# Where the value cache's 32 split chunks are slotted between key, value and query tiles

## The chip, the core and the metric

The program runs on one core of one Trainium2 chip. The engines are named as in the profile: PE (TensorE, matmuls and transposes), DVE (VectorE), ACT (ScalarE), POOL (GpSimd) and SP (SyncE, which only issues transfers here). Each engine runs its own instruction list strictly in order and waits on semaphores that the others raise; ACT too issues transfers from its list. The metric is the device time of one execution in microseconds, lower is better.

## The reference, cut to what matters

The block is: a session encoder and a convolutional state-space layer, then paged attention, then a small gated feed-forward part, all on 32 x 32 tokens of width 512. The change concerns what is done ahead of attention:

```python
q = jnp.einsum('bsd,ed->bse', x, Wq).reshape(bsz, seqlen, HQ, D)      # 1024 x 4096
k = jnp.einsum('bsd,ed->bse', x, Wk).reshape(bsz, seqlen, HK, D)      # 1024 x 1024
v = jnp.einsum('bsd,ed->bse', x, Wv).reshape(bsz, seqlen, HK, D)      # 1024 x 1024
q = _rmsnorm(q, q_norm_w);  k = _rmsnorm(k, k_norm_w)
q = _rope(q, pos);          k = _rope(k, pos)
kc = k_cache[block_table].reshape(bsz, L, HK, D)
vc = v_cache[block_table].reshape(bsz, L, HK, D)                      # v_cache is (64, 32, 8, 128) float32
...
probs = jax.nn.softmax(scores, axis=-1)
o = jnp.einsum('bhqk,bkhd->bqhd', probs, v_all)
```

## The kernel before, in words

Float32 products are made of float16 pairs: each operand is cut into a high half and a low half (value minus high half), and three float16 matmuls replace one float32 matmul. The value cache needs this cut too. It is 64 x 32 rows of 1024 numbers, worked off in 32 **chunks** of 128 rows x 512 columns. A chunk c goes through five steps on three queues:

1. `cache_load(c)` (L920, ACT issues it, 256 KB) brings it to one of four landing buffers `vland`; it first waits until the low half of chunk c - 4 is made.
2. `cache_high(c)` (L930, ACT) writes the float16 high half to one of three buffers `vcut`; it first waits for the load and, on `s_vout`, until the store of chunk c - 3 has landed.
3. `cache_low(c)` (L651, POOL) writes the low half.
4. `cache_store(c)` (L925, ACT issues it, 256 KB) writes both to the scratch array `vc_s`; it first waits for the low half of c.
5. Attention later gathers pages from `vc_s`.

On ACT all of these come out of one call: `cache_high(c)` does step 2 for c, then `cache_load(c + 3)`, then `cache_store(c - 1)`. Both of the last two wait for the low half of chunk c - 1.

The **key and value phase** makes 16 key tiles and 16 value tiles (128 tokens x 512 columns each) in the fixed order `KV_ORDER`: k0 k1 k2, then v0 k3 v1 k4 ... v4 k7, then v5 v6 v7, k8 k9 k10, v8 k11 ... v12 k15, v13 v14 v15. PE projects a tile with 12 matmuls (L1838). For a key tile ACT then squares it (`squares`, L901 and L903) and takes a root (L908), DVE rotates it (`rotate`, L1404 and L1407), POOL adds the two rotated parts (L664) and, one key tile later, scales it (`scale_key`, L658); PE turns the heads of key n - 2 (four transposes, L1852) right after it has projected key n, ACT and DVE cut the turned tile (L913, L1420). For a value tile ACT and DVE cut it straight from its bank (L943, L1425). In three places, and once more before the queries, both ACT and DVE also cut the next weights (`split_weights`, L816 and L1259). PE may project into one of four banks only after the tile that used it has been read.

The **query turns** are four rounds of 16 query tiles: project (L1838), `squares`, `rotate`, add on POOL (L685), turn two tiles later (L1852), cut by ACT (L986) and DVE (L1469). In turns 1 and 2 ACT and POOL also cut pages of the key cache, into the memory in which the chunk buffers lay; so after turn 0 ACT waits until all chunk stores have landed (`s_vout`) before it issues the first page loads (L977).

The chunks are interleaved by hand, with the same rule on ACT and POOL: in the key and value phase one chunk behind each value tile and each even key tile (24 chunks), in turn 0 one behind each even query tile (8 chunks). The lines on ACT that decide it (POOL has the same two conditions):

```python
                if kind == "v" or n % 2 == 0:
                    cache_high(chunk)
...
                    if isinstance(i, int) and i == 0 and n % 2 == 0:
                        cache_high(KTILES + VTILES // 2 + n // 2)
```

Of the kernel before, what the change touches and what calls it, by code (L numbers as in the profile page):

```python
# [85 lines left out]
KTILES, VTILES, QTILES = 16, 16, 16  # L86
# [28 lines left out]
def encoder_attention_memory(nc, t):  # L115
    with ExitStack() as ctx:
# [485 lines left out]
        def _(pool):  # L602
# [46 lines left out]
            def cache_low(c):  # L649
                pool.wait_ge(s_vch, c + 1)  # L650
                pool.tensor_tensor(vcut[c % OUT16][:, 1, :], vland[c % LAND], vcut[c % OUT16][:, 0, :],  # L651
                                   ALU.subtract).then_inc(s_vcl, 1)

            def scale_key(n):
                pool.wait_ge(s_kr2, n + 1)
                pool.wait_ge(s_add, n + 1)
                x = heads(ab[:, n % 4, 0, :])
                pool.tensor_tensor(x, x, bc(kms[:, n, :], 2, [P, REP, D]), ALU.mult).then_inc(s_kn, 1)  # L658

            chunk = 0  # L660
            for kind, n in KV_ORDER:
                if kind == "k":
                    pool.wait_ge(s_ab, n + 1)
                    pool.tensor_tensor(ab[:, n % 4, 0, :], ab[:, n % 4, 0, :], ab[:, n % 4, 1, :], ALU.add).then_inc(s_add, 1)  # L664
                    if n >= 1:
                        scale_key(n - 1)
                elif n == 13:
                    scale_key(KTILES - 1)
                if kind == "v" or n % 2 == 0:
                    cache_low(chunk)  # L670
                    chunk += 1

# [9 lines left out]
            def pool_queries(i, pages=False):  # L682
                for n in range(QTILES):
                    pool.wait_ge(s_ab, KTILES + QTILES * i + n + 1)
                    pool.tensor_tensor(ab[:, n % 4, 0, :], ab[:, n % 4, 0, :], ab[:, n % 4, 1, :], ALU.add).then_inc(s_add, 1)  # L685
                    if pages:
# [1 line left out]
                        pool.wait_ge(s_kh, pc + 1)  # L688
                        pool.tensor_tensor(K16[:, ds(2 * pc, 2), 1, :], vo[:, n % 4, :].rearrange("p (a n) -> p a n", a=2),
                                           K16[:, ds(2 * pc, 2), 0, :], ALU.subtract).then_inc(s_kl, 1)  # L690
                    if isinstance(i, int) and i == 0 and n % 2 == 0:
                        cache_low(KTILES + VTILES // 2 + n // 2)
                    if isinstance(i, int) and i == QTURNS - 1:
                        if n == 0:

# [11 lines left out]
            with pool.Fori(1, 3) as i:  # L707
                pool_queries(i, pages=True)
# [55 lines left out]
        def _(act):  # L764
# [181 lines left out]
            for kind, n in KV_ORDER:  # L946
# [11 lines left out]
                else:  # L958
# [4 lines left out]
                        split_weights(2, 0)  # L963
                    elif n == 7:
                        split_weights(3, 1)
                if kind == "v" or n % 2 == 0:
                    cache_high(chunk)
                    chunk += 1
            for n in range(KTILES - 2, KTILES):
# [23 lines left out]
            def act_queries(i, pages=False):  # L993
# [3 lines left out]
                for n in range(QTILES):  # L997
# [12 lines left out]
                    if pages:  # L1010
# [3 lines left out]
                                       ACT.Copy).then_inc(s_kh, 1)  # L1014
                        if n + 3 < QTILES:
                            load_pages(pc + 3, n + 3)
                    if isinstance(i, int) and i == 0 and n % 2 == 0:
                        cache_high(KTILES + VTILES // 2 + n // 2)

                    if isinstance(i, int) and i == QTURNS - 1 and n == WTILES + 1:  # L1020
                        act.wait_ge(s_kst, 32)
# [1147 lines left out]
```

## Time and profile before

| | us |
|---|---|
| median of three runs | 1234.57 |
| lowest, highest | 1231.37, 1249.32 |
| the profiled execution, its own time | 1234.12 |
| its span in the trace | 1232.3 |
| PE busy | 1182.5 (96%) |
| DVE, ACT, POOL busy | 855.9, 733.2, 660.1 (69%, 59%, 54%) |
| key and value phase | 172 to 277 |
| query turn 0 | 277 to 330 |
| query turns 1 to 3 | 330 to 482 |
| attention and what follows | 482 to 1232 |

The busy time of PE overstates its work, because matmuls are pipelined and their ends are modelled; what tells is where PE stood idle and for whom. On the chain that ended last, PE holds 79% and POOL 7%, of which L651, the low half of the chunks, is 2%.

### The profile page before, as it was taken

Reading aid. Unit: us, or ns where it says so; the run is one execution under the profiler, and the core shown is the slowest. Engines: PE = TensorE matmul, PEld = TensorE weight load, DVE = VectorE, ACT = ScalarE, POOL = GpSimd, SP = SyncE. Lnnn points to the kernel's source line nnn. Section 1 sums busy time; section 2 is a strip of 40 time slices with the busy share of each in tenths; the row PEclk is TensorE's granted clock in tenths of the full one; section 3 lists DMA queues with packets and bytes.
Section 4 is the critical chain, followed back from the end, with each engine's and each line's share of the span. In section 5 each row is a group of like instructions: output and inputs, shape, how many; then the busy total and the mean of one; then the engine's idle time right before and its main releaser. Section 6 shows DMA issues by size and latency. Waiting matters only on the chain.

```text
span 1232.3 us, 32671 instructions
## 1 busy us (share of the span) xinstructions
PE 1182.5 (96%) x9575; PEld 768.7 (62%) x9575; DVE 855.9 (69%) x1896; ACT 733.2 (59%) x1691; POOL 660.1 (54%) x1097
## 2 busy tenths in 40 slices
PE   9999979889999996999999999999999989999998
PEld 3456644444555553788888888888888874444444
DVE  5486964557788887888888888888888865242237
ACT  3464554555666654777777777777777764131222
POOL 5300056675588846777777777777778730000020
PEclk9899899999999998999999999999999999999999
DMA  6200035578586635777777777777777879734001
GB/s 187 91 1 1 0 103 179 174 240 295 179 246 211 184 115 148 197 216 209 209 208 209 213 212 203 217 209 210 207 209 207 217 202 306 210 107 139 1 1 69
DMA packets 153309, 207.55 MB, mean 168 GB/s; under 512 B 16673, under 2 KB 107169, under 8 KB 152994
## 3 DMA queue, kind: packets, MB, share of 16 engines
q1 hardware_dynamic: 134706, 180.96, 52.5%
q10 hardware_dynamic: 18544, 25.86, 6.4%
q8 instruction: 30, 0.49, 0.2%
q14 instruction: 29, 0.24, 0.1%
HBM read 154.33 MB, written 52.43 MB: 168 GB/s over the span
## 4 chain that ended last, share of the span: by engine, by line
PE 79%; POOL 7%; issue 5%; DVE 5%; ACT 2%; SPq 1%; POOLq 1%; DMA 1%; ACTq 0%; DVEq 0%
PE psum L1995 14%; PE psum L1944 13%; PE psum L1915 13%; PE psum L1838 11%; PE psum L1929 9%; PE psum L1947 2%; POOL KT L651 2%; PE psum L1852 2%; PE psum L1927 2%; POOL ab L664 1%; PE psum L1674 1%; PE psum L1666 1%; POOL ab L658 1%; PE psum L1917 1%; POOL x L648 1%
## 5 line engine op out<-in xcount | busy, mean ns | idle before, releaser
L1838 PE MATMUL psum<-w,x 128*128 128x512 f16 x1152 | 262.4, 380 | 3.7 <-POOL x L648 1.8
L1508 DVE CUSTOM_DVE_ANT_0 prob<-psum,mask,nrow 128x544 f32<-128x544 f32 x256 | 199.3, 779 | 89.8 <-PE psum L1917 87.0
L715 POOL TENSOR_SCALAR prob<-prob,ri 128x544 f32<-128x544 f32 x256 | 184.6, 721 | 107.4 <-DVE ri L1515 98.6
L1915 PE MATMUL psum<-kring,q 128*128 128x512 f16 x768 | 223.4, 381 | 6.2 <-DVE mx L1508 3.2
L1054 ACT ACTIVATE phi<-psum 128x512 f16<-128x512 f32 (+1 forms) x256 | 166.0, 649 | 105.9 <-PE psum L1929 105.8
L1944 PE MATMUL psum<-phi,vring 128*128 128x128 f16 x2048 | 206.7, 219 | 1.7 <-DVE plo L1521 1.7
L1521 DVE TENSOR_TENSOR plo<-psum,phi 128x512 f16<-128x512 f32 (+1 forms) x256 | 193.6, 757 | 13.1 <-ACT phi L1054 4.8
L1046 ACT ACTIVATE prob<-prob,mx 128x544 f32<-128x544 f32 x256 | 191.7, 749 | 12.7 <-DVE mx L1508 6.1
L680 POOL COPY kring<-KT 128x256 f32 x512 | 188.2, 399 | 14.4 <-issue 6.9
L1838 PEld LDWEIGHTS psum<-w,x 128*128 128x128 f16 x1152 | 112.9, 98 | 123.9 <-issue 6.1
L1944 PE MATMUL psum<-plo,vring 128*128 128x128 f16 x1024 | 184.7, 219 | 0.0
L1995 PE MATMUL psum<-wo,o 128*128 128x512 f16 x768 | 168.5, 381 | 2.7 <-DVE o L1564 2.7
L1944 PEld LDWEIGHTS psum<-phi,vring 128*128 128x128 f16 x2048 | 168.1, 98 | 1.9 <-ACT phi L1054 1.9
L1929 PE MATMUL psum<-pkb,prob 128*128 128x128 f32 x1024 | 158.8, 278 | 1.0 <-POOL prob L715 1.0
L1917 PE MATMUL psum<-kring,q 128*128 128x32 f16 x768 | 137.3, 179 | 0.0
L1995 PEld LDWEIGHTS psum<-wo,o 128*128 128x128 f16 x768 | 75.4, 98 | 93.1 <-issue 5.0
L1929 PEld LDWEIGHTS psum<-pkb,prob 128*128 128x128 f32 x1024 | 114.5, 142 | 16.4 <-POOL prob L715 1.6
L1915 PEld LDWEIGHTS psum<-kring,q 128*128 128x128 f16 x768 | 75.2, 98 | 70.3 <-issue 4.1
L685 POOL TENSOR_TENSOR ab<-ab 128x512 f32<-128x512 f32 x64 | 81.2, 1270 | 55.7 <-DVE ab L1407 54.7
L760 POOL TENSOR_TENSOR x2T<-x2T,hT 128x4096 f32<-128x4096 f32 x1 | 8.8, 8820 | 182.8 <-DVE hT L1576 182.8
L1944 PEld LDWEIGHTS psum<-plo,vring 128*128 128x128 f16 x1024 | 100.2, 98 | 1.4
L1404 DVE TENSOR_TENSOR ab<-psum,tabs 128x512 f32<-128x512 f32 x80 | 55.1, 689 | 64.8 <-ACT vo L903 32.7
(287 smaller groups left out, 1900.0 us busy)
## 6 DMA issues: line engine op xcount, KB each, us to landing
vring<-vc_s SPq DMA_DIRECT2D x512, 128.0 KB, 3.0
q_s<-stage SPq DMA_DIRECT2D x16, 1024.0 KB, 5.5
o_s<-oring SPq DMA_DIRECT2D x32, 512.0 KB, 2.6
q<-q_s SPq DMA_DIRECT2D x31, 512.0 KB, 3.2
oland<-o_s SPq DMA_DIRECT2D x8, 1792.0 KB, 11.6
KT<-in_vc ACTq DMA_DIRECT2D x32, 256.0 KB, 3.3
vc_s<-KT ACTq DMA_DIRECT2D x32, 256.0 KB, 3.6
wland<-in_wqT SPq DMA_DIRECT2D x8, 1024.0 KB, 8.7
```

The costliest lines, as they stand in the source:

```text
L680: pool.tensor_copy(kring[:, par, n, :], KT[:, ds(page * (HK * S), HK * S)]).then_inc(s_kc, 1)
L715: pool.tensor_scalar(prob[:, slot, :], prob[:, slot, :], ri[:, slot:slot + 1], PSCALE, ALU.mult, ALU.mult).then_inc(s_pn, 1)
L1046: act.activation(prob[:, slot, :], prob[:, slot, :], ACT.Exp, bias=mx[:, slot:slot + 1], scale=-1.0, accum_out=rs[:, slot:slot + 1]).then_ ...
L1054: act.activation(phi[:, half, LC * u:LC * u + LC + P * u], turned(u), ACT.Copy).then_inc(s_ph, 1)
L1508: dve.tensor_tensor_reduce(out=prob[:, slot, :], in0=score(k), in1=mask[:, k // 8 % 2, :], scale=nrow[:, k // 8 % 2, group(k):group(k) + 1 ...
L1521: dve.tensor_tensor(plo[:, half, at], turned(u), phi[:, half, at], ALU.subtract).then_inc(s_pl, 1)
L1838: mm = pe.matmul(out, lhsT=lhsT, rhs=rhs, start=(k == 0 and a + b == 0), stop=(k == KC - 1 and a == 1))
L1915: pe.matmul(s[:, 0:LC].rearrange("p (a c) -> p a c", c=S), lhsT=q, rhs=kring16[:, par, 0:NPP, l, S * g:S * g + S], start=m == 0, stop=m == 2)
L1917: mm = pe.matmul(s[:, LC:LK], lhsT=q, rhs=kring16[:, par, NPP, l, S * g:S * g + S], start=m == 0, stop=m == 2)
L1929: mm = pe.transpose(bank(4 + u)[:, P * c:P * c + P], prob[:, slot, P * c:P * c + P], G("ident"))
L1944: pe.matmul(o, lhsT=vring[:, par, c, l, D * g:D * g + D], rhs=part[:, half, at], start=(c == 0 and l == 0 and part is phi), stop=False)
L1995: mm = pe.matmul(bank(m), lhsT=o16[:, par, a, r, P * m:P * m + P], rhs=wo16[:, par, b, r, :], start=first and par + r + n == 0, stop=last ...
```

## The change

Two lines are changed on each of ACT and POOL. The even key tiles no longer carry a chunk, the value tiles still do, and in turn 0 every query tile carries one: 16 chunks in the key and value phase and 16 in turn 0, in place of 24 and 8. The number of chunks, their buffers, their transfers and everything on PE, DVE and SP are as before.

```diff
@@ POOL, key and value phase
-                if kind == "v" or n % 2 == 0:
+                if kind == "v":
                     cache_low(chunk)
                     chunk += 1
@@ POOL, pool_queries
-                    if isinstance(i, int) and i == 0 and n % 2 == 0:
-                        cache_low(KTILES + VTILES // 2 + n // 2)
+                    if isinstance(i, int) and i == 0:
+                        cache_low(VTILES + n)
@@ ACT, key and value phase
-                if kind == "v" or n % 2 == 0:
+                if kind == "v":
                     cache_high(chunk)
                     chunk += 1
@@ ACT, act_queries
-                    if isinstance(i, int) and i == 0 and n % 2 == 0:
-                        cache_high(KTILES + VTILES // 2 + n // 2)
+                    if isinstance(i, int) and i == 0:
+                        cache_high(VTILES + n)
```

On POOL at the start of the key and value phase, from the last splitting of x (L648) on, there stood before (L664 adds, L651 low half of a chunk, L658 scales):

```order
L648 TENSOR_TENSOR x<-x2T,x 128x512 x8
L664 TENSOR_TENSOR ab<-ab 128x512
L651 TENSOR_TENSOR KT<-KT 128x512
L664 TENSOR_TENSOR ab<-ab 128x512
L658 TENSOR_TENSOR ab<-ab,kms 128x512
L664 TENSOR_TENSOR ab<-ab 128x512
L658 TENSOR_TENSOR ab<-ab,kms 128x512
L651 TENSOR_TENSOR KT<-KT 128x512 x2
```

and now:

```order
L648 TENSOR_TENSOR x<-x2T,x 128x512 x8
L664 TENSOR_TENSOR ab<-ab 128x512 x2
L658 TENSOR_TENSOR ab<-ab,kms 128x512
L664 TENSOR_TENSOR ab<-ab 128x512
L658 TENSOR_TENSOR ab<-ab,kms 128x512
L651 TENSOR_TENSOR KT<-KT 128x512
```

The chunk between the first two adds is gone, and so is the second of the pair behind the second scaling: a chunk now stands only behind v0, v1 and so on.

On ACT at the end of the stretch of key tiles, around k14, v12 and k15 (L943 is the cut of v12, the L901 behind it begins k15), there stood before:

```order
L913 ACTIVATE stage<-psum 128x4x128
L930 ACTIVATE KT<-KT 128x512
L920 DMA KT<-in_vc 128x512
L925 DMA vc_s<-KT 256x1x512
L943 ACTIVATE KT<-psum 128x512
L930 ACTIVATE KT<-KT 128x512
L920 DMA KT<-in_vc 128x512
L925 DMA vc_s<-KT 256x1x512
L901 ACTIVATE vo,kms<-psum 128x128 x2
```

and now:

```order
L913 ACTIVATE stage<-psum 128x4x128
L943 ACTIVATE KT<-psum 128x512
L930 ACTIVATE KT<-KT 128x512
L920 DMA KT<-in_vc 128x512
L925 DMA vc_s<-KT 256x1x512
L901 ACTIVATE vo,kms<-psum 128x128 x2
```

The load and the store that stand in front of L901 now wait for a low half that has two tiles' time instead of one.

On ACT in turn 0, query tiles 1 to 3 (L901 begins a tile, L986 cuts a turned one), there stood before:

```order
L901 ACTIVATE stage,qss<-psum 128x128 x2
L903 ACTIVATE stage<-psum 128x256
L901 ACTIVATE stage,qss<-psum 128x128 x2
L903 ACTIVATE stage<-psum 128x256
L986 ACTIVATE stage<-psum 128x4x128
L930 ACTIVATE KT<-KT 128x512
L920 DMA KT<-in_vc 128x512
L925 DMA vc_s<-KT 256x1x512
L901 ACTIVATE stage,qss<-psum 128x128 x2
```

and now:

```order
L901 ACTIVATE stage,qss<-psum 128x128 x2
L903 ACTIVATE stage<-psum 128x256
L930 ACTIVATE KT<-KT 128x512
L920 DMA KT<-in_vc 128x512
L925 DMA vc_s<-KT 256x1x512
L901 ACTIVATE stage,qss<-psum 128x128 x2
L903 ACTIVATE stage<-psum 128x256
L986 ACTIVATE stage<-psum 128x4x128
L930 ACTIVATE KT<-KT 128x512
L920 DMA KT<-in_vc 128x512
L925 DMA vc_s<-KT 256x1x512
L901 ACTIVATE stage,qss<-psum 128x128 x2
```

Between any two tiles' squares there is now a cut, a load and a store with their waits. At the end of turn 0 the last chunk stands behind query tile 15, where it stood behind tile 14.

## Rows read from the trace of the kernel before

**Rows 1.** Windows: stretch, length, busy us (count) by engine, PEclk, DMA share, GB/s
```profile
172.00:277.00 105.00, 92.63 (x449) 45.25 (x450) 55.93 (x114) 51.33 (x154) 74.10 (x61) 0.98 0.60 194
277.00:297.00 20.00, 18.74 (x94) 9.38 (x95) 14.18 (x27) 11.78 (x40) 10.00 (x9) 1.00 1.04 350
297.00:330.00 33.00, 33.00 (x176) 17.96 (x175) 26.74 (x56) 18.14 (x66) 19.71 (x17) 1.00 0.63 193
```

**Rows 2.** Timeline of PE: start, length, instruction, count, idle before it
```profile
183.13 0.66 PE L1852 MATMUL psum<-pkb,ab 128*128 128x128 f32 x4 [3.05 <-POOL ab L658]
...
230.17 1.11 PE L1852 MATMUL psum<-pkb,ab 128*128 128x128 f32 x4 [4.40 <-POOL ab L658]
231.07 3.81 PE L1838 MATMUL psum<-w,x 128*128 128x512 f16 x12
...
246.42 0.65 PE L1852 MATMUL psum<-pkb,ab 128*128 128x128 f32 x4 [0.31 <-POOL ab L658]
...
271.43 0.66 PE L1852 MATMUL psum<-pkb,ab 128*128 128x128 f32 x4 [2.33 <-POOL ab L658]
...
276.95 7.93 PE L1838 MATMUL psum<-w,x 128*128 128x512 f16 x36 [1.84 <-DVE KT L1425]
286.14 0.66 PE L1852 MATMUL psum<-pkb,ab 128*128 128x128 f32 x4 [1.26 <-POOL ab L685]
...
289.66 2.75 PE L1838 MATMUL psum<-w,x 128*128 128x512 f16 x12
292.25 0.60 PE L1852 MATMUL psum<-pkb,ab 128*128 128x128 f32 x4
...
335.57 0.66 PE L1852 MATMUL psum<-pkb,ab 128*128 128x128 f32 x4 [0.79 <-POOL ab L685]
```

**Rows 3.** Timeline of POOL, the same columns
```profile
179.71 1.15 POOL L651 TENSOR_TENSOR KT<-KT 128x512 f16<-128x512 f32 x1
180.82 1.26 POOL L664 TENSOR_TENSOR ab<-ab 128x512 f32<-128x512 f32 x1
...
262.49 2.27 POOL L651 TENSOR_TENSOR KT<-KT 128x512 f16<-128x512 f32 x2
...
268.30 4.08 POOL L658 TENSOR_TENSOR ab<-ab,kms 128x512 f32<-128x512 f32 x2
...
286.05 1.16 POOL L651 TENSOR_TENSOR KT<-KT 128x512 f16<-128x512 f32 x1
...
328.11 1.27 POOL L685 TENSOR_TENSOR ab<-ab 128x512 f32<-128x512 f32 x1 [0.64 <-DVE ab L1407]
```

**Rows 4.** Timeline of ACT and of its transfers' issue (ACTq), the same columns
```profile
263.68 0.34 ACTq L920 DMA_DIRECT2D KT<-in_vc  x1
...
264.70 0.28 ACT L901 ACTIVATE vo<-psum 128x128 f32<-128x128 f32 x1 [2.65 <-issue]
...
285.16 0.28 ACT L901 ACTIVATE stage<-psum 128x128 f32<-128x128 f32 x1 [1.17 <-DVE qss L1411]
...
327.50 0.54 ACTq L925 DMA_DIRECT2D vc_s<-KT  x1
330.30 1.49 ACTq L977 DMA_DIRECT2D vo<-in_kcT  x3
331.88 0.28 ACT L901 ACTIVATE stage<-psum 128x128 f32<-128x128 f32 x1 [4.76 <-PE psum L1838]
```

**Rows 5.** Transfers issued from 172 to 270: KB each, median us to landing
```profile
vc_s<-KT ACTq DMA_DIRECT2D x21, 256.0 KB, 3.3
```

**Rows 6.** The same from 277 to 297
```profile
vc_s<-KT ACTq DMA_DIRECT2D x4, 256.0 KB, 7.5
```

**Rows 7.** The same from 297 to 330
```profile
vc_s<-KT ACTq DMA_DIRECT2D x6, 256.0 KB, 5.2
```

**Rows 8.** Line L925, the chunk stores: issue to landing
```profile
DMA to landing us min/median/max: 2.7/3.6/8.7
```

**Rows 9.** Line L930, the high halves: ns min/median/max, first and last start
```profile
L930 ACT ACTIVATE KT<-KT x32: 619/628/684, 175.7 to 324.0; 128x512 f16<-128x512 f32 x32
```

## The prediction

> **What bounds the kernel now.** I read the busy time by stretch first, to see which engine each stage rests on [rows 1]. In the key and value phase PE is busy for 92.6 of 105 us, POOL for 74.1, ACT for 51.3; in turn 0 (277 to 330) PE is busy for 51.7 of 53, POOL for 29.7, ACT for 29.9. So PE sets the pace in both, and another engine counts only where PE waits. The timeline of PE shows those places [rows 2]. Two query tiles, from the transposes at 286.14 to those at 292.25, take 6.11 us, of which 0.05 is the first transposes' start after idling: 3.03 a tile, 2.59 of it (289.66 to 292.25) in the 12 matmuls. The waits are 3.05 us at 180.1 to 183.1, two of 0.3 (one of them at 246.4), 4.40 before 230.17, 2.33 before 271.43, 1.84 before 276.95, 1.26 before 286.14 and 0.79 before 335.57. That is 14.3 us: more than this cannot be won in this part of the program, and no later stage is touched by the change.
>
> **The key and value phase: what goes.** Eight chunks leave it, on ACT 8 cuts, 8 loads and 8 stores, on POOL 8 low halves. I price each wait by what stands in front of it.
>
> - First wait, 3.05. POOL does chunk 0 at 179.71 between two adds, and the second add starts at 180.82 [rows 3]. It could follow the first add at about 179.87, since the rotated tile is there about then. Gain 0.95.
> - The two waits of 0.3, and 2.33 before 271.43. Here ACT begins k15 at 264.70 after 2.65 us without work of its own; just ahead of it the load of 263.68 could only be issued then [rows 4], because the low half that it waits for is the first of a pair that POOL starts at 262.49 and ends at 263.6 [rows 3]. With a chunk only behind value tiles that low half is done a tile earlier, so L901 starts when PE is done with k15, near 263.5: 1.2 us sooner. The add, the weight split and the scaling behind it (a pair with 4.08 us [rows 3], held up while DVE splits weights) all move with it. Gain 1.2 at 271.43, and the two 0.3 vanish: 0.6. The same head start exists at other odd keys, where PE doesn't wait and it buys nothing.
> - 1.84 before 276.95: PE waits for the cut of v15, which ACT began 0.7 late behind its load and store. With the scaling 1.2 earlier that delay goes. Gain 0.7.
> - 4.40 before 230.17 stays. It comes from v5, v6 and v7, whose chunks remain, between two weight splits; the removed chunk of k8 stands behind it. After it PE is slow for a while: the transposes take 1.11 instead of 0.66 and the 12 matmuls 3.81 instead of 2.75 [rows 2], 1.5 us in all, with a mean granted clock of 0.98 in this stretch against 1.00 elsewhere [rows 1]. That stays as well.
>
> Sum 3.45 us. From below 2 (if the chain at k15 is caught up by the weight split), from above 4.7 (all five but for 4.40, and more of the first).
>
> **Turn 0: what comes.** Eight more cuts on ACT (0.63 each [rows 9]) and eight more low halves on POOL (1.16 [rows 3]): ACT goes from 29.9 to about 35 of 53 us, POOL from 29.7 to 39. By busy time both are hidden under PE's 51.7. The waits aren't so sure, and there are two.
>
> The first is the wait for the low half. On ACT the load and the store of tile n + 1 now stand in front of the squares of tile n + 2, and wait for the low half made behind the add of tile n. From the squares of a tile to its transposes it takes 335.57 - 331.88 = 3.69 [rows 2, 4], 1.16 more to the low half, and about 0.9 to issue a load and a store: 5.75 us for two tiles, where PE takes 6.06. That holds, but with 0.15 us to spare per tile, so a delay is hardly ever made good. And there is one at the start: the low half behind tile 0 ends at 287.2 [rows 3], so the squares of tile 2 start at 288.2 or later instead of 285.16 [rows 4]. PE wants tile 2 turned at 292.25, so 288.6 is the latest for its squares. The slack is used up from tile 2 on.
>
> The second is the wait for the store. `cache_high(c + 1)` waits until the store of c - 2 has landed, and only behind it is the store of c issued. With L from issue to landing, two tiles need L + 0.5 us. Against PE's 6.06 this decides at L = 5.6. Before, a chunk came every second tile, and L could be twice that. Stores landed in 3.3 us in the key and value phase [rows 5], but in 7.5 from 277 to 297 [rows 6], where the transfer engines are full (share 1.04, 350 GB/s [rows 1]) with the key stores and the next weights, and in 5.2 from 297 to 330 [rows 7]; the slowest took 8.7 [rows 8]. The change adds 8 x 0.52 MB = 4.2 MB to turn 0's 20 x 350 + 33 x 193 = 13.4 MB. 17.6 MB in 53 us is 332 GB/s, close to the 350 of the full stretch. So landings can't be quicker than now. I take 8 us for the full stretch, which three more chunks lengthen from 297 to about 301, and 6 behind it. At 8 a tile takes 4.25, so 1.2 more than PE, for tiles 3 to 6: 4.9 us, less 0.5 of slack. At 6 it takes 3.25, 0.2 more for some five of the nine tiles behind: 1. **Turn 0 costs 5.4.** From below 0 (landing under 5.6 throughout), from above 12 (8 us for ten tiles).
>
> The Trainium skill gives a reason for less ("DMA: Bandwidth & Descriptors", section "Queues, rings and completion order"): each transfer engine serves the queues that have work in turn, packet by packet, so ACT's small transfers don't stand behind SP's large ones. By that rule ACT's queue would have half of the 350 GB/s while SP's is full; with the 2.7 of the quickest landing [rows 8], of which 0.26 / 0.35 = 0.7 is moving, a load and a store of one tile would land within an estimated 2.0 + 0.52 / 0.175 = 5.0 us, turn 0 would cost nothing, and the sum would be 1233.7. The trace doesn't agree: 7.5 in the full stretch.
>
> **The end of turn 0.** The last chunk moves from tile 14 to tile 15. Before, its store was issued at 327.50, the page loads at 330.30 once it had landed, the squares of the next tile at 331.88, and PE waited 0.79 for their transposes [rows 2, 4]. Now the low half follows the add of tile 15, which starts at 328.11 [rows 3]: 328.11 + 1.25 + 1.15 = 330.5 for the store's issue. Everything behind it, PE's transposes too, is 3.0 us later. Nothing hides it, since PE waited there already. If PE's idle time of then 3.8 us slows its clock, as 4.40 did and 3.05 did not [rows 2], up to 1.5 more; I leave that out of the sum. If SP's stores still fill the engines, the last store lands 1 to 2 us later than in the 2.8 of now.
>
> **Sum.** - 3.45 + 5.4 + 3.0 = + 4.95 on the profiled execution's own 1234.12 (span 1232.3 and 1.8 around it): 1239.1. The median of the three runs, 1234.57, is 0.5 above that execution, which changes nothing.
>
> **Rivals.**
> - *The stores land in time.* ACT's landings stay below 5.6 us, as in the key and value phase; turn 0 costs 0 and the sum is - 3.45 + 3.0 = - 0.5: 1233.7. For it: only the first 20 us are full now. Against: 7.5 in the full stretch and 5.2 behind it [rows 6, 7], with half the chunks. The Trainium skill's rule above, on the same page and section, would end here.
> - *Transfers bound all of turn 0.* Landing stays at 8 us for 16 tiles: 16 x 1.2 = 19 in place of 5.4, and the sum is 1252.7. For it: 332 of 350 GB/s. Against: a slower ACT also asks for less, so the queue drains.
> - *Faster: the wait of 4.40 goes too.* If the 1.2 us that PE and ACT arrive sooner shift the low half of v5's chunk ahead of DVE's weight split rather than under it, PE's wait falls by up to 2 us and its clock never drops (1.5). With turn 0 at 0 that gives 1233.7 - 3.5 = 1230.2. It decides at about 0.6 us of shift between the two. Against: all that stands there starts from the same tile v5, so it moves together.
> - *Nothing moves.* Also about 1234, since the chunks are the same in number; the end of turn 0 alone contradicts it.
>
> **How the numbers follow.** Forecast (turn 0 costs 1 to 12, the sum 1235 to 1246): 0.6. Stores in time: 0.2. All of turn 0 bound: 0.12. Faster: 0.08. The range of 8 in 10 takes in the second case, most of the first and part of the third: 1231 to 1249. Two per cent are 24.7 us, about what a measurement of this kernel can tell from no change; the faster case is 4 us away and only the far end of the third, with the clock's 1.5 and a late last store, comes near. So 0.01 faster, 0.96 same, 0.03 slower.
>
> **What would show it.** PE's first wait near 2.1 instead of 3.05; none at the places of 0.3; about 1.1 before k14's transposes and 4.4 still there before k7's. PE's turn 0 starts 3 to 4 us sooner than 276.95. In turn 0 PE waits of 1 to 3 us at tiles 3 to 7, with L930 on ACT released by a chunk store that took 7 us or more, and a window of that turn above 300 GB/s. At its end an idle time of PE of 3 to 5 us instead of 0.79. The forecast is wrong if PE runs through turn 0 without waits, or if the last store doesn't hold up the page loads; it is wrong in size if landings stay near 5 or near 8 all through.

## The result, and the profile after

| | before | after |
|---|---|---|
| median | 1234.57 us | 1240.17 us |
| lowest to highest | 1231.09 to 1249.32 | 1239.25 to 1241.35 |
| the profiled execution, its own time | 1234.12 | 1241.35 |
| its span | 1232.3 | 1239.6 |
| ratio after / before, 95% interval | | 1.0056 (1.003 to 1.0081) |

The change costs 5.6 us by the medians. The interval leaves out "no change": by it the cost is 3.7 to 10 us, under 1%. The profiled execution after is 7.3 us longer in its span than the one before. Where this lies is read from the timeline of PE. After, with start, length, instruction, count and the idle time before it:

```profile
169.23 7.93 PE L1838 MATMUL psum<-w,x 128*128 128x512 f16 x36 [1.84 <-POOL x L648]
179.28 0.66 PE L1852 MATMUL psum<-pkb,ab 128*128 128x128 f32 x4 [2.12 <-POOL ab L658]
...
225.81 0.66 PE L1852 MATMUL psum<-pkb,ab 128*128 128x128 f32 x4 [4.40 <-POOL ab L658]
...
265.60 0.66 PE L1852 MATMUL psum<-pkb,ab 128*128 128x128 f32 x4 [1.15 <-POOL ab L658]
...
271.09 7.93 PE L1838 MATMUL psum<-w,x 128*128 128x512 f16 x36 [1.81 <-DVE KT L1425]
280.26 0.66 PE L1852 MATMUL psum<-pkb,ab 128*128 128x128 f32 x4 [1.24 <-POOL ab L685]
...
295.78 0.65 PE L1852 MATMUL psum<-pkb,ab 128*128 128x128 f32 x4 [2.78 <-POOL ab L685]
...
315.20 0.66 PE L1852 MATMUL psum<-pkb,ab 128*128 128x128 f32 x4 [1.04 <-POOL ab L685]
...
327.83 0.66 PE L1852 MATMUL psum<-pkb,ab 128*128 128x128 f32 x4 [2.85 <-POOL ab L685]
328.33 4.44 PE L1838 MATMUL psum<-w,x 128*128 128x512 f16 x12
...
342.11 0.66 PE L1852 MATMUL psum<-pkb,ab 128*128 128x128 f32 x4 [3.29 <-POOL ab L685]
342.61 4.44 PE L1838 MATMUL psum<-w,x 128*128 128x512 f16 x12
```

Two rows of before that [rows 2] did not need, the start of the key and value phase and a wait in turn 1:

```profile
172.16 7.93 PE L1838 MATMUL psum<-w,x 128*128 128x512 f16 x36 [1.85 <-POOL x L648]
...
342.68 0.66 PE L1852 MATMUL psum<-pkb,ab 128*128 128x128 f32 x4 [0.83 <-POOL ab L685]
```

Against [rows 2]: the first wait of the key and value phase is 2.12 instead of 3.05, both waits of 0.3 are gone, 4.40 is unchanged, 2.33 has become 1.15, and 1.84 is 1.81. From 172.16 to 276.95 the phase took 104.79 us before, from 169.23 to 271.09 it takes 101.86: 2.9 gained. From there to the transposes of the first tile of turn 1 it is 58.62 before (276.95 to 335.57) and 71.02 after (271.09 to 342.11): 12.4 lost. Two tiles later the difference is 13.1, since PE is at 4.44 instead of 2.75 us for 12 matmuls once more, and before had a wait of 0.83 there. From that point to the first scores of attention it is 134.85 before and 134.80 after. So the change's own sum in these two executions is 13.1 - 2.9 = 10.2 us. The span shows 7.3, because the execution after reached 169.23 where the other reached 172.16, for a reason that isn't the change (last section): a kernel with before's whole key and value phase, the first experiment below, reached it at 169.21.

Windows of after, with the columns of [rows 1]:

```profile
169.00:271.00 102.00, 92.37 (x448) 45.20 (x448) 56.31 (x114) 47.37 (x146) 65.19 (x53) 0.98 0.48 158
271.00:291.00 20.00, 18.48 (x92) 9.19 (x93) 11.28 (x21) 9.04 (x28) 9.09 (x8) 1.00 1.04 350
291.00:310.00 19.00, 16.22 (x86) 8.53 (x84) 13.58 (x31) 13.58 (x44) 13.91 (x12) 1.00 0.72 228
310.00:324.00 14.00, 12.69 (x67) 6.44 (x65) 9.29 (x16) 6.17 (x22) 9.64 (x8) 1.00 0.87 259
324.00:338.00 14.00, 11.15 (x50) 5.39 (x49) 6.73 (x15) 5.60 (x21) 8.05 (x7) 0.88 0.62 190
```

In these lines the columns behind the length are PE, its weight loads, DVE, ACT and POOL, then the granted clock (1.00 is full speed), the share of the transfer engines and GB/s. No engine is busy throughout turn 0, not even PE: at its end 11.2 of 14 us, with a mean granted clock of 0.88. The transfer engines are full (1.04) in the first 20 us only, as before.

ACT in the same execution, its cuts of chunks (L930), its squares (L901) and the transfers that it issues. Around tiles 3 and 4, around tiles 12 and 13, and at the end of the turn:

```profile
281.72 1.21 ACTq L925 DMA_DIRECT2D vc_s<-KT  x1
...
291.05 0.63 ACT L930 ACTIVATE KT<-KT 128x512 f16<-128x512 f32 x1 [4.38 <-DMA vc_s<-KT]
...
292.10 0.28 ACT L901 ACTIVATE stage<-psum 128x128 f32<-128x128 f32 x1 [0.42 <-issue]
...
323.10 0.63 ACT L930 ACTIVATE KT<-KT 128x512 f16<-128x512 f32 x1 [4.24 <-DMA vc_s<-KT]
...
324.15 0.28 ACT L901 ACTIVATE stage<-psum 128x128 f32<-128x128 f32 x1 [0.42 <-issue]
...
331.26 3.61 ACTq L925 DMA_DIRECT2D vc_s<-KT  x2
336.84 1.50 ACTq L977 DMA_DIRECT2D vo<-in_kcT  x3
338.43 0.28 ACT L901 ACTIVATE stage<-psum 128x128 f32<-128x128 f32 x1 [6.96 <-issue]
```

The store issued at 281.72 landed 9.2 us later, at 290.9, and the cut three chunks on had stood waiting for it for 4.4 us. The squares of tile 4 are behind that cut, and PE can transpose tile 4 only 3.68 us after them (295.78 - 292.10, against 3.69 before), 2.78 us after PE itself was ready. The same happens once more: 323.10, 324.15, 327.83. At the end the page loads go out at 336.84, when the last store has landed, and PE gets its transposes at 342.11.

The landing of the chunk stores of after, issued from 271 to 291:

```profile
vc_s<-KT ACTq DMA_DIRECT2D x4, 256.0 KB, 7.7
```

and from 310 to 324, beside the weights of turn 1:

```profile
wland<-in_wqT SPq DMA_DIRECT2D x1, 1024.0 KB, 12.2
vc_s<-KT ACTq DMA_DIRECT2D x3, 256.0 KB, 7.7
```

### The profile page after: what moved, and what is told of

Read it like the earlier page. It is cut to its first block, busy times and chain, and to the rows that moved or that the text cites. A ratio compares the mean times of both kernels' runs of the same rounds, so it can differ in the third digit from the quotient of the medians.

```text
span 1239.6 us, 32671 instructions
## 1 busy us (share of the span) xinstructions
PE 1185.1 (96%) x9575; PEld 769.2 (62%) x9575; DVE 856.2 (69%) x1896; ACT 733.8 (59%) x1691; POOL 662.0 (53%) x1097
## 4 chain that ended last, share of the span: by engine, by line
PE 78%; POOL 6%; DVE 5%; issue 4%; ACT 3%; DMA 2%; ACTq 1%; POOLq 1%; DVEq 0%
PE psum L1915 14%; PE psum L1944 14%; PE psum L1995 14%; PE psum L1838 11%; PE psum L1929 9%; PE psum L1947 2%; DMA vc_s<-KT 2%; POOL KT L651 2%; PE psum L1852 2%; PE psum L1927 2%; PE psum L1674 1%; PE psum L1666 1%; POOL ab L664 1%; PE psum L1917 1%; POOL x L648 1%
## 5 line engine op out<-in xcount | busy, mean ns | idle before, releaser
L1838 PE MATMUL psum<-w,x 128*128 128x512 f16 x1152 | 266.4, 384 | 3.7 <-POOL x L648 1.8
L1046 ACT ACTIVATE prob<-prob,mx 128x544 f32<-128x544 f32 x256 | 191.7, 749 | 13.1 <-DVE mx L1508 6.5
L680 POOL COPY kring<-KT 128x256 f32 x512 | 188.2, 399 | 14.3 <-issue 6.8
```

The lines of the kernel that those rows point to most:

```text
L680: pool.tensor_copy(kring[:, par, n, :], KT[:, ds(page * (HK * S), HK * S)]).then_inc(s_kc, 1)
L1046: act.activation(prob[:, slot, :], prob[:, slot, :], ACT.Exp, bias=mx[:, slot:slot + 1], scale=-1.0, accum_out=rs[:, slot:slot + 1]).then_ ...
L1838: mm = pe.matmul(out, lhsT=lhsT, rhs=rhs, start=(k == 0 and a + b == 0), stop=(k == KC - 1 and a == 1))
```

## The experiments

Each kernel was timed beside the kernel before on the same chip, and gives a ratio to it. Beside the ratio stands what the profiled execution of each shows on PE's timeline: the key and value phase, the stretch from query tile 0 to the first transposes of turn 1, and the two tiles behind them.

| kernel | median us | ratio to before (95%) | key phase | turn 0 and its end | next two tiles |
|---|---|---|---|---|---|
| before | | | 104.79 | 58.62 | 7.11 |
| after | 1240.17 | 1.0056 (1.003 to 1.0081) | 101.86 | 71.02 | 7.80 |
| after_again | 1241.81 | 1.0073 (1.0039 to 1.0106) | 103.48 | 70.49 | 7.79 |
| e2_turn_part | 1246.07 | 1.0087 (1.0057 to 1.0116) | 108.87 | 68.60 | 7.63 |
| e3_six_out | 1238.39 | 1.0017 (1.0 to 1.0034) | 103.38 | 64.79 | 8.94 |
| e12_two_out | 1264.14 | 1.0261 (1.023 to 1.0293) | 103.52 | 85.81 | 8.63 |
| e5_loose | 1231.52 | 0.9971 (0.9951 to 0.9991) | 99.77 | 61.57 | 7.63 |
| e4_wait_later | 1239.96 | 1.0036 (1.0016 to 1.0055) | 103.56 | 67.62 | 7.75 |
| e10_end_free | 1235.25 | 1.0016 (0.999 to 1.0042) | 101.90 | 64.97 | 7.73 |
| e7_before_later | 1231.21 | 0.9964 (0.9945 to 0.9984) | 104.77 | 57.67 | 6.29 |
| e1_spread | 1238.85 | 1.0039 (1.0021 to 1.0056) | 103.41 | 57.69 | 7.14 |
| e6_all_loose | 1225.32 | 0.9916 (0.9884 to 0.9947) | 99.76 | 57.63 | 7.58 |
| e11_before_all_loose | 1226.37 | 0.9936 (0.9915 to 0.9958) | 102.24 | 57.83 | 6.37 |

The last three columns are of one execution each, and one thing in them comes and goes from one execution to the next: the slow stretch of PE behind a wait. Behind the first wait of the key phase it is 1.7 us long in seven of the nine traces with the new placement (not in after and e10_end_free), and 2.9 us long in two of the four with the old one (e2_turn_part and e11_before_all_loose, but not before and e7_before_later). So a difference of 1.7 or 2.9 us in the key phase column may be this alone. It may also be one reason why most kernels look worse against before by the three columns than by their ratios, by 2 to 5 us; that isn't shown.

**The turn 0 part alone.** Before's key phase, and 16 chunks in turn 0, the last eight of them the first eight once more:

```diff
-CHUNKS = 32
+CHUNKS = 40
         def cache_rows(c):
+            c %= 32
@@ ACT, and the same with cache_low on POOL
-                    if isinstance(i, int) and i == 0 and n % 2 == 0:
-                        cache_high(KTILES + VTILES // 2 + n // 2)
+                    if isinstance(i, int) and i == 0:
+                        cache_high(KTILES + VTILES // 2 + n)
```

> The turn 0 half of the change alone: the key and value phase of before with its 24 chunks, and a chunk behind each of the 16 query tiles of turn 0. The eight extra chunks repeat the first eight (same rows, same values), so 40 are worked off instead of 32. Theory (the cost sits in turn 0 and at its end, and does not depend on the key phase): from the start of query tile 0's matmuls to the same point of turn 1 PE needs 12 to 13 us more than before, as in the changed kernel, and nothing is given back: 11 to 14 us above before, near 1247. Rival (the two halves depend on each other, because the lighter key phase starts turn 0 with other transfers in flight): less than 8 or more than 16 us above before.

Measured: ratio 1.0087, 10.8 us over before by the medians (1246.07 against 1235.27 for before, timed beside it). Turn 0, its end and the next two tiles take 76.2 us against 65.7 of before, 10.5 more; the profiled execution also needed 4.1 us more in the key phase, though nothing in it differs from before. The trace shows where:

```profile
180.20 1.12 PE L1852 MATMUL psum<-pkb,ab 128*128 128x128 f32 x4 [3.06 <-POOL ab L658]
181.10 7.76 PE L1838 MATMUL psum<-w,x 128*128 128x512 f16 x24
```

Before took 0.66 us for the transposes [rows 2] and, for the matmuls,

```profile
183.62 5.34 PE L1838 MATMUL psum<-w,x 128*128 128x512 f16 x24
```

behind the same wait. That is 2.9 us of slower PE. Behind the wait of 2.33 it is 1.6 us slower as well (1.11 and 3.89 in place of 0.66 and 2.75), behind 4.40 by 0.2, and the wait before query tile 0 is 0.5 shorter. Together 4.1. So the cost of the change sits in turn 0 and its end, and it is there without the lighter key phase. The stretch is 1.5 us short of the 12 expected at least, the time 0.2 short of the 11, and the rival's marks of 8 and 16 are not reached: nothing points to a dependence of the halves.

**Six store buffers.** The changed kernel, with

```diff
-LAND, OUT16 = 4, 3
+LAND, OUT16 = 4, 6
```

and three more semaphores, borrowed from the encoder's gather, that is done by then.

> The changed kernel with six buffers for the cut chunks instead of three, so that the cut of a chunk waits for the store six chunks back. The wait for the low half is untouched. Theory (in turn 0 ACT waits for stores that take 7.5 to 9 us to land): the three waits of ACT's cut for a store, 8.8 us together, are gone, and with them PE's waits of 2.78 and 2.85 us and the slow clock behind the second: 5 to 7.5 us below the changed kernel, 1233 to 1235, at or slightly below before. Rival (the cost of turn 0 is the wait for the low half, which stands in front of each load and store): at most 1.5 us below the changed kernel, 1239 or more.

PE's waits from query tile 0 on, in this kernel (its lines are one further down):

```profile
282.70 0.66 PE L1853 MATMUL psum<-pkb,ab 128*128 128x128 f32 x4 [1.23 <-POOL ab L686]
289.19 0.66 PE L1853 MATMUL psum<-pkb,ab 128*128 128x128 f32 x4 [0.21 <-POOL ab L686]
315.02 0.66 PE L1853 MATMUL psum<-pkb,ab 128*128 128x128 f32 x4 [1.27 <-POOL ab L686]
338.34 1.11 PE L1853 MATMUL psum<-pkb,ab 128*128 128x128 f32 x4 [4.86 <-POOL ab L686]
```

The two waits of 2.8 are gone, and with them every wait of ACT's cut for a store. The stretch is 6.2 us shorter than after's, 5.1 with the two tiles behind it. Part of the gain is taken back at the end of turn 0, where PE now arrives sooner and waits 4.86 instead of 3.29. By the ratios to before the gain is 0.39%, 4.8 us, with intervals that overlap at their ends; by the plain medians, taken at different times, only 1.8. That is short of the 5 to 7.5 expected, and above the rival's 1.5. So the wait for the landing of a store is the larger part of what holds turn 0.

The wait for a low half was left in place, and it isn't free: 0.21 us at tile 2 and a part in the 1.27 at 315.02, which isn't a wait for a store. Ahead of it stand

```profile
310.36 3.02 POOL L652 TENSOR_TENSOR KT<-KT 128x512 f16<-128x512 f32 x1
...
313.41 0.33 ACTq L921 DMA_DIRECT2D KT<-in_vc  x1
```

The low half took 3.02 us beside DVE's weight split (309.80 to 312.37), and the load left as it ended. PE's add at this place comes late by the same weight split. The split is there in before too, without a wait of PE, because ACT is ahead there: the squares of this tile start 5.8 us ahead of its transposes (310.64, 316.46). Here each tile's squares stand behind a load that waits for the low half just made, and they start only 3.6 us before PE is ready (310.15, 313.75). The next kernel but one, in which that wait is loosened too, has no wait here.

**Two store buffers.** The opposite edit, `OUT16 = 2`.

> The changed kernel with two buffers for the cut chunks instead of three: the cut of a chunk waits for the store two chunks back, so one tile needs the landing time and 0.5 us more, instead of two. Theory (turn 0 is paced by landing over buffers): with 8 us in the full stretch and 3.3 to 4 us in quiet ones a tile takes 8.5 and 3.8 to 4.5 us instead of 3.03, so turn 0 grows by another 15 to 30 us; 1255 to 1270. Rival (the landing matters only at the two places where PE waited 2.8 us): 1240 to 1248.

Measured 1264.14 us, 2.6% over before. ACT's cuts of chunks in the middle of turn 0, which all wait for a store now, three in a row:

```profile
293.95 0.63 ACT L930 ACTIVATE KT<-KT 128x512 f16<-128x512 f32 x1 [1.34 <-DMA vc_s<-KT]
...
297.63 0.63 ACT L930 ACTIVATE KT<-KT 128x512 f16<-128x512 f32 x1 [1.25 <-DMA vc_s<-KT]
...
301.28 0.63 ACT L930 ACTIVATE KT<-KT 128x512 f16<-128x512 f32 x1 [1.22 <-DMA vc_s<-KT]
```

They stand 3.68 and 3.65 us apart, a little less than the 3.8 to 4.5 expected. That is the median landing of 3.2 us in this stretch and 0.5 more, and not PE's 3.03. That is the prediction's loop with one tile in it instead of two. Six, three and two buffers give 64.8, 71.0 and 85.8 us for the stretch.

**Both waits of turn 0 loosened.** Six store buffers, five landing buffers, and a store two chunks behind its cut:

```diff
-LAND, OUT16 = 4, 3
+LAND, OUT16 = 5, 6
-                if c >= 1:
-                    cache_store(c - 1)
+                if c >= 2:
+                    cache_store(c - 2)
@@ after turn 0
+            cache_store(CHUNKS - 2)
             cache_store(CHUNKS - 1)
```

> The changed kernel with both waits in turn 0 loosened: six buffers for the cut chunks and five to land in, and a store is issued two chunks behind the cut instead of one, so neither a load nor a store waits for the low half just ahead. The end of turn 0 is as in the changed kernel (two stores are left there). Theory: PE's waits inside turn 0 are gone (from 7.1 us to under 1), the wait at its end stays near 4.9 us with the slow clock behind it, as with six buffers alone: 1 to 2 us below the run with six buffers alone, 5.5 to 8 below the changed kernel. Rival (it is the rate of the transfers that holds turn 0): waits of PE of 3 us or more stay inside it, with ACT waiting for loads.

Transfers issued from 269 to 290 in this kernel:

```profile
vc_s<-KT ACTq DMA_DIRECT2D x7, 256.0 KB, 8.1
KT<-in_vc ACTq DMA_DIRECT2D x6, 256.0 KB, 7.7
```

Stores and loads land as late as ever, and later, but PE has only two waits from tile 0 on, 1.36 at tile 0 and 3.63 at the end of turn 0, and none inside it. So it was never the rate of the transfers, only who stood behind a landing or a low half. The median is 1231.52; by the ratios this is 5.7 us below six buffers alone and 10.5 below the changed kernel (expected were 1 to 2 and 5.5 to 8). Two things are larger than expected: PE's wait at the end is 1.2 us shorter than with six buffers alone, and the key phase is 99.77 us, though with the slow stretch of 1.7 behind its first wait. There PE's wait of 4.40 has become 2.80. In the kernels above ACT's cut of v7 and the weight split behind it wait until POOL is done with v5's low half, which runs beside DVE's weight split: in after, the load behind it leaves at 216.41 and the cut of v7 begins at 217.43, after 2.87 us without work. Here the cut of v7 begins at 217.53 after 1.26 us, though PE reached this part 1.7 us later. With the store and the load a chunk further behind ACT doesn't wait for that low half any more. Which of the two, the fifth landing buffer or the later store, does how much was not tried.

**The end of turn 0: one wait moved.** The changed kernel with

```diff
-            for n in range(OUT16):
-                act.wait_ge(s_vout[n], 16 * ((CHUNKS - n + OUT16 - 1) // OUT16))
-            for i in range(1, 3):
-                act_queries(i, pages=True)
+            act_queries(1, pages=True)
+            for n in range(OUT16):
+                act.wait_ge(s_vout[n], 16 * ((CHUNKS - n + OUT16 - 1) // OUT16))
+            act_queries(2, pages=True)
```

> The changed kernel with one wait moved: ACT waits for the landing of all chunk stores behind turn 1 and not behind turn 0. The pages cut in turn 1 go to the lower half of the key cache's memory, the chunk buffers lie in the upper half. The last store is still issued where it was, and still waits for its low half. Theory (the last store's landing holds up the page loads and with them the first tile of turn 1): ACT's page loads go out 2 us sooner, PE's wait at the end of turn 0 falls from 3.3 to about 1.3 us, and the slow clock behind it (1.7 us) may go too: 2 to 3.7 us below the changed kernel. Rival (the low half of the last chunk, or turn 1's first transposes, hold PE anyway): no difference, within 0.7 us of the changed kernel.

```profile
331.08 3.62 ACTq L925 DMA_DIRECT2D vc_s<-KT  x2
334.93 1.41 ACTq L977 DMA_DIRECT2D vo<-in_kcT  x3
```

ACT's page loads go out 0.2 us behind the end of the last store's issue (331.08 + 3.62 = 334.70), where in after 2.0 lay between (334.87 to 336.84). The stretch with the two tiles behind it is 3.4 us shorter than after's. Of this 1.8 is the moved wait. The other 1.6 is luck: ACT's second wait inside turn 0 was 2.60 in this execution and not 4.24 (3.53 in the second trace of the changed kernel). PE came sooner by as much, so its wait at the end did not fall to the 1.3 expected (3.47). The ratio is 0.2% lower, 2.5 us, which would fit the 2 to 3.7 expected, but the two intervals overlap.

**The same wait moved in the kernel before.**

> The kernel before with the same wait moved behind turn 1. Theory: its page loads go out 2.2 us sooner and PE's wait of 0.79 us at the end of turn 0 goes, with at most the 0.83 behind it: 0.8 to 1.6 us below before, hardly to be told from it. Rival (moving that wait is worth the full 2.2 to 3 us in both kernels): 2 us or more below before.

Its PE has no wait any more between tile 0 of turn 0 and the end of turn 3; the two of 0.79 and 0.83 are gone, and 1.8 us of the stretch. By the trace the theory holds. The ratio, 0.9964, says 4.4 us (2.0 to 6.8), which is more than the trace accounts for, more than the 0.8 to 1.6 expected, and past the rival's mark of 2. The interval starts just above the 1.8; what the rest is stays open.

**The end freed altogether.** The wait is moved as above, and the last chunk's store is issued behind the first tile of turn 1:

```diff
-            cache_store(CHUNKS - 1)
@@ act_queries, behind a tile's page loads
+                    if i == 1 and n == 0:
+                        cache_store(CHUNKS - 1)
```

> The changed kernel with the end of turn 0 freed: the last chunk's store is issued behind the first tile of turn 1, and the wait for all landings is behind turn 1. Turn 0 itself is untouched. Theory (the end costs 3 to 5 us by itself: the last low half, the store's landing, the slow clock): no wait of PE above 1 us at the end of turn 0, 4 to 6 us below the changed kernel, and 2 us or more below the run in which only the wait was moved. Rival (behind the crowded turn 0 ACT is late anyway): at most 3 us below the changed kernel.

```profile
331.03 0.54 ACTq L925 DMA_DIRECT2D vc_s<-KT  x1
331.80 1.67 ACTq L977 DMA_DIRECT2D vo<-in_kcT  x3
```

PE waits 0.52 us at the end of turn 0 instead of 3.29, and 1.45 two tiles later. The stretch with its two tiles is 72.7 us, 6.1 less than after's 78.8; by the ratios 4.9 us less, with intervals that overlap. But not all of this is the end. Turn 0's own large waits are still there, yet shorter in this execution (2.46 and 1.90), and the two small ones are not: with the slow stretch behind one of them 6.0 us against 8.8. At the end itself 3.29 us of wait and 1.7 of slower PE have become 0.52 and 1.45: 3.0 us. So about 3 us of the 13 can be had at the end, where the last low half, the landing and the slower PE behind the wait form a chain. The 4 to 6 expected fit the ratios, the rival's "at most 3" fits this part of the trace.

**The key phase part, with the other chunks spread out.** 16 chunks behind value tiles, 8 in turn 0, 8 in turn 1, with the wait and the last store behind turn 1:

```diff
@@ POOL, and the same with cache_high on ACT
-                    if isinstance(i, int) and i == 0:
-                        cache_low(VTILES + n)
+                    if isinstance(i, int) and i < 2 and n % 2 == 0:
+                        cache_low(VTILES + 8 * i + n // 2)
```

> The key phase half of the change alone, with nothing crowded into turn 0: a chunk behind each value tile (16), behind each even query tile of turn 0 (8) and behind each even query tile of turn 1 (8). The wait for all stores moves behind turn 1, with the last store; the page loads of turns 1 and 2 count on other semaphores, and POOL's turns 1 and 2 are written out instead of looped. Theory (the key phase gains 2.9 us by itself, turn 0 with a chunk every second tile has no waits, and nothing stands at its end): key and value phase near 101.9 to 103.5 us instead of 104.8, turn 0 as before less its two waits at the end (1.6): 3 to 5 us below before, if turn 1 takes its chunks without waits of PE. Rival (the transfers of turn 1, pages and chunks together, hold up ACT as those of turn 0 did): the time is within 1 us of before or above it.

The median is 1238.85 against 1234.95 for before, timed beside it: 3.9 us slower, where 3 to 5 faster were expected, and more than the rival's 1. The theory's first two parts hold: the key phase takes 103.41 us, 1.4 less than before with the slow stretch of 1.7 in it, and turn 0 takes 57.69, 0.9 less than before, with no wait inside it. The third fails: from 337.54, two tiles into turn 1, PE's way to attention takes 144.25 us instead of 134.85. ACT's waits from 325 to 390 (in us together, times, longest):

```profile
ACT KT L930 <- POOL KT L689: 9.7, 6, 1.8
...
ACT KT L1013 <- DMA vo<-in_kcT: 1.6, 1, 1.6
```

The rival was right that ACT is held up in turn 1, but not by what. It is hardly a landing (1.6 us), but POOL: in turn 1 each page load waits on ACT for the low half of the page three before, which was just made, and the chunk's cut, load and store stand behind that wait and in front of the next squares. POOL's list grew by the chunk's low half too.

**Both together.** The loosened turn 0 and the freed end.

> Both together: the loosened turn 0 and the freed end. Theory (the three costs named are all there is): PE runs through turn 0 and its end with under 1.5 us of waits, the key phase keeps its gain, and the kernel is 3.5 to 6 us below before, near 1230. Rival (16 chunks in turn 0 cost PE something that none of these waits is): at or above before.

Measured 1225.32 us, ratio 0.9916: 9.6 us below before by the medians (6.5 to 14.3 by the interval), more than the 3.5 to 6 expected. The three columns of the trace give 5.6. All of PE's waits from the key phase to turn 3:

```profile
180.21 0.74 PE L1855 MATMUL psum<-pkb,ab 128*128 128x128 f32 x4 [2.12 <-POOL ab L659]
226.82 0.66 PE L1855 MATMUL psum<-pkb,ab 128*128 128x128 f32 x4 [2.79 <-POOL ab L659]
264.92 0.66 PE L1855 MATMUL psum<-pkb,ab 128*128 128x128 f32 x4 [1.16 <-POOL ab L659]
269.92 7.93 PE L1841 MATMUL psum<-w,x 128*128 128x512 f16 x36 [1.31 <-DVE KT L1428]
279.07 0.66 PE L1855 MATMUL psum<-pkb,ab 128*128 128x128 f32 x4 [1.22 <-POOL ab L686]
335.13 0.66 PE L1855 MATMUL psum<-pkb,ab 128*128 128x128 f32 x4 [1.36 <-POOL ab L686]
```

With 1.22 at tile 0 and 1.36 behind the end PE waits more than the 1.5 us expected, but no longer than before did at these places (1.26, and 0.79 with 0.83). The sixteen chunks in turn 0 cost PE nothing by themselves. What they cost were three waits: for the landing of a store, for the low half just ahead, and for the last landing at the end. This version beats both kernels.

**The old placement with the same edits.**

> The placement of before (24 chunks in the key phase, 8 in turn 0) with the same loosened waits and freed end as the run that combined both. It tells what the placement itself is worth once no tile waits for the chunk just ahead. Theory: PE's first wait stays at 3.05 us against 2.1, since that is a low half in front of an add and not a wait for a chunk; the waits of 0.3 go, the one before k14's transposes and the one of 4.4 shrink as they did: key phase 1 to 2 us longer than with the new placement, turn 0 alike, 6 to 9 us below before, 1226 to 1229. Rival (without the waits eight more chunks in the key phase cost PE 3 us or more): 1230 or above.

1226.37 us, ratio 0.9936, as expected. The key phase is 2.5 us longer than with the new placement (102.24 against 99.76): the first wait is 3.06 again, and the slow stretch behind it is 2.9 us and not 1.7. Turn 0 and its end are alike (57.83), the next two tiles 1.2 shorter. That leaves 1.5 us by the traces; by the times (1.1 us between the medians, intervals that overlap) the two can't be told apart. So the gain is in the buffers, the later store and the moved wait. What the placement is worth with them is not shown to be more than nothing; without them it costs.

**The changed kernel again.**

> The changed kernel again, to have it on the same chip and in the same rounds as the next two. Theory (the cost is inside turn 0 and at its end, 10.2 us net with the key phase's gain; the early encoder stage varies by 3 us by itself from one execution to the next): 5 to 10 us above before, with PE's waits in turn 0 and at its end within 1 us of the first trace. Rival (the measured 5.6 us was mostly chance): under 3 us above before.

Measured 7.9 us over before by the medians, 1.0073 (4.8 to 13 us). PE's waits from tile 0 on are 1.22, 0.18, 2.94, 2.21 and 3.32 with slow stretches behind each of the last three (12 matmuls in 4.44, 4.44 and 4.04), against 1.24, 0.19, 2.78, 1.04, 0.27, 2.85 and 3.29 in the first trace, where 2.78 had none behind it. The small two at 315.20 and 318.71 are not there; the others are, within 0.7. The key phase took 103.48 us and not 101.86, with a slow stretch of 1.7 behind its first wait.

## Why the prediction was right

The forecast was 1239.1 against a measured 1240.17, by the mechanism that it named. But its sum of + 4.95 us is smaller than the 10.2 that the two traces show for the change alone, and the closeness owes something to chance: the early stage was 2.9 us quicker in the profiled execution after. The ratio's interval allows 3.7 to 10, and inside the term for turn 0 one half was put too high and the other too low. Step by step:

- *The first wait: gain 0.95.* Right, 0.93 (3.05 to 2.12).
- *The two waits of 0.3, and 1.2 before 271.43.* Right: both gone, 2.33 has become 1.15, a gain of 1.18.
- *0.7 before 276.95.* Wrong: 1.84 has become 1.81. The step said that the delay goes when the scaling is 1.2 us earlier. The tile v15 came 1.2 us earlier as well, and ACT's load and store in front of its cut with it; the runs that issue the store a chunk later shorten this wait, to 1.31. (It is 1.31 in the first experiment too, where PE itself was 1.6 us slower just ahead of it.)
- *4.40 stays, and PE is slow behind it.* Right as a forecast. Its reason was incomplete: the wait holds chunks' waits too, and falls to 2.8 with them loosened.
- Sum of the key phase: 3.45 forecast, 2.9 measured; in the second trace of the changed kernel 1.3, since PE was slow behind its first wait. The prediction had read from one trace that a wait of 3.05 doesn't slow PE; in two of four traces with the old placement it did.
- *Turn 0 costs 5.4, through stores that land late.* The mechanism is right, and so is its first place: the store of tile 1 landed in 9.2 us, the cut at tile 3 waited for it, and PE lost 2.78 us at tile 4. The sizes are off. The waits sum to 7.1 (0.19, 2.78, 1.04, 0.27, 2.85), and the slow clock behind the last adds 1.7 (4.44 - 2.75): 8.8. The first half was put too high: 1.2 a tile over four tiles less the slack, 4.4, came to one wait of 2.78 and the 0.19 ahead of it. The second half was put too low, 1 us from landings of 6, and cost 4.5 with its slower PE. The step that failed there is "landings can't be quicker than now": they were 3.1 to 3.7 us for most stores behind 291 (5.9 for one), and 9.1 and 7.7 where the weights of turn 1 were loaded, and the one of 9.1 cost 2.85 us at once. A mean hid what a single late store does. The other 1.3 us (1.04 and 0.27) come from a term that the sum put at nothing, the wait for the low half with hardly any slack: it turned a weight split on DVE into a wait of PE.
- *The wait for the low half uses up the slack at tile 2.* Right: a wait of 0.19 there. It went on to cost more, as just said.
- *The end costs 3.0.* PE's wait grew from 0.79 to 3.29, by 2.5. The slow clock that was left out of the sum came (1.7), and before's wait of 0.83 behind it went: 3.4. With the 8.8 that is 12.2 of the 13.1; most of the rest is that a wait lengthens the step from tile to tile by 0.15 to 0.2 us more than its own length, and there are more of them.
- The Trainium skill's rule on shared transfer engines ("DMA: Bandwidth & Descriptors", section "Queues, rings and completion order") had been weighed: by it a load and a store of one tile would land in an estimated 5.0 us beside SP's large ones. The trace after doesn't agree, with 7.7 in both crowded stretches and 9.2 once. The rival that the stores land in time, with which that rule went, fell too.
- The rival that transfers bound all of turn 0 fell as well: landings were short again behind 291, and with 8.1 us of landing and more buffers there was no wait inside turn 0. The rival by which 4.40 shrinks did not happen here, though it can be made to happen. That the end of turn 0 would tell the change from no change was so.

What stays open: the 4.4 us that the moved wait brought in the kernel before, of which the trace shows 1.8; and, of the same kind, the 10.4 us that the ratio gives the run that combined both, of which its trace shows 5.6.

## What to carry to other kernels

Work that is hidden by busy time can still cost, if it brings its waits into an engine's in-order list: price the wait for a landing, not only the work. Here, with the store issued one chunk behind its cut, that price is the landing time and 0.5 us over the number of buffers less one, against the bound engine's tile time: 3.7 us with two buffers and a landing of 3.2. Take the landing from the most crowded stretch that the work will meet, and count every such stretch, since one late transfer is enough: landings of 9.2 and 9.1 us cost 2.78 and 2.85. Before moving pieces about to dodge waits, look for the buffers and the order that remove them: here they took the old placement 0.64% below before (0.42 to 0.85) and the new one 0.84% (0.53 to 1.16), so between the two placements these times then show no difference.

## What the runs showed of the hardware

The same instructions of the encoder stage, which no kernel here changes, ran at different granted clocks in different executions. Windows from 44 to 52 and 52 to 62 us, of before:

```profile
44.00:52.00 8.00, 5.72 (x13) 1.70 (x12) 0.17 (x1) 6.04 (x11) 1.26 (x1) 0.80 0.00 1
52.00:62.00 10.00, 10.00 (x53) 6.46 (x52) 6.28 (x10) 2.53 (x8) 2.54 (x2) 0.82 0.01 2
```

and of after:

```profile
44.00:52.00 8.00, 5.72 (x21) 2.23 (x20) 0.92 (x3) 6.11 (x11) 1.26 (x1) 1.00 0.00 1
52.00:62.00 10.00, 9.75 (x68) 6.52 (x66) 7.82 (x15) 5.24 (x12) 4.09 (x6) 1.00 0.01 2
```

A mean of 0.80 lies between the two levels of 1.2 and 2.4 GHz. The start of the key phase goes with it over all thirteen traces: with 1.00 in both windows it began at 169.2 to 169.3 (seven traces, with the old and the new placement), with 0.79 and 1.00 at 170.2 to 170.5 (four, after_again among them), with 0.80 and 0.82 at 172.16 (before), and with 0.84 and 0.78 at 172.85 (e7_before_later). Nor does a wait of PE tell by its length whether the clock falls behind it: in the trace after, 12 matmuls took 2.75 us behind a wait of 2.78 and 4.44 behind one of 2.85. Behind the wait of 3.05 or 3.06 before the first transposes 24 matmuls took 5.34 us in two traces, 7.76 and 7.82 in two others. And the issue of a store by ACT, 0.55 us as a rule, took 1.2 to 1.6 us four times between 270 and 300 in the trace after (1.21 at 281.72), in or just behind the stretch in which the transfer engines were full, which puts another 0.7 to 1 us in front of the next squares.
